# Packed edge tiles, filling products and unrolled steps in the two graph convolutions of a one-core graph network

### Which function is being tuned?

```python
def _gcn_conv(x, edge_index, W, b, num_nodes):
    src, dst = (edge_index[0], edge_index[1])
    loop = jnp.arange(num_nodes, dtype=src.dtype)
    src = jnp.concatenate([src, loop])
    dst = jnp.concatenate([dst, loop])
    deg = jax.ops.segment_sum(jnp.ones_like(dst, dtype=x.dtype), dst, num_segments=num_nodes)
    dis = jnp.where(deg > 0, jax.lax.rsqrt(jnp.maximum(deg, 1.0)), 0.0)
    norm = dis[src] * dis[dst]
    h = x @ W
    msg = h[src] * norm[:, None]
    out = jax.ops.segment_sum(msg, dst, num_segments=num_nodes)
    return out + b

z = _gcn_conv(x, edge_index, W1, b1, n)
z = _gcn_conv(z, edge_index, W2, b2, n)
z = jnp.where(z >= 0, z, prelu_a[None, :] * z)
```

### What does the change do?

The list is packed: the sorted edges stand without padding in 831 tiles. A tile that holds edges of several blocks is used in one step for each of them, so that there are 879 steps. Three tables, made in `combine_and_project`, give each step its block, its tile and its slot in the buffer. GpSimd gathers 831 tiles into a ring of 64 slots and waits by a count of products done; SyncE counts the tiles that have landed. In the first convolution ScalarE writes each step's key column (879 small copies), which the second uses again. TensorE loads the slot's offset into a register, makes the product, and three more products of 512 columns in bf16 into a bank that nothing reads. VectorE's and ScalarE's steps are written out without loops; TensorE keeps a loop of 22 steps a turn. The blocks go in reverse order.

```diff
-CUT_B = cut(1, 22)
+TB = -(-EDGES // P)
+UB = 22
+SB = TB + NB - 1
+CUT_B = Cut(1, 1, SB, TB, TB + 2, UB, SB // UB)
+RB = 64
...
-def gather_rows(pool, size, table, rows, records, s_pass, s_rows, s_used):
-    G, UN = size.G, size.UN
-    for u in range(size.NSUP):
-        s = u % UN
-        if u >= UN:
-            pool.wait_ge(s_used[s], u // UN)
-            pool.sem_inc(s_pass, 1)
-        for j in range(G):
-            pool.indirect_dma_start(
-                out=rows[s][:, j, :], out_offset=None, in_=table,
-                in_offset=bass.IndirectOffsetOnAxis(ap=records[:, u * G + j, 0:1], axis=0)).then_inc(s_rows[s], 16)
...
+def gather_tiles(pool, table, rows, records, s_pass, s_rows, s_out):
+    for t in range(TB):
+        s = t % RB
+        if t >= RB:
+            pool.wait_ge(s_out, t - RB + NB)
+            pool.sem_inc(s_pass, 1)
+        pool.indirect_dma_start(
+            out=rows[:, s * D:(s + 1) * D], out_offset=None, in_=table,
+            in_offset=bass.IndirectOffsetOnAxis(ap=records[:, t, 0:1], axis=0)).then_inc(s_rows[s], 16)
+
+def step_tables(nc, dve, ch, m, tmp):
+    v = nc.vector
+    count, block = tmp
+    one = m.ones_f[0:1, 0:1].to_broadcast([1, SB])
+    ch.step(v.tensor_tensor_scan(count[:], one, one, 0.0, ALU.mult, ALU.add))
+    ch.step(v.tensor_scalar(m.first_of[:], m.lane_row[:, 0:NB], float(P), None, ALU.mult))
+    ch.link(v.tensor_copy(block[:], m.etab_b[:]))
+    ch.step(v.tensor_scalar(m.etab_b[:], block[:], -1.0, float(NB - 1), ALU.mult, ALU.add))
+    ch.link(v.tensor_tensor(count[:], count[:], block[:], ALU.subtract))
+    ch.link(v.tensor_scalar_min(count[:], count[:], float(TB)))
+    ch.link(v.tensor_scalar(m.tile_b[:], count[:], -1.0, None, ALU.add))
+    ch.link(v.tensor_single_scalar(m.slot_b[:], m.tile_b[:], RB - 1, ALU.bitwise_and))
+    ch.link(v.tensor_single_scalar(m.slot_b[:], m.slot_b[:], D.bit_length() - 1, ALU.logical_shift_left))
...
         @block.tensor
         def _(pe):
-            with pe.Fori(0, STEPS) as i:
-                for s in range(UN):
-                    u, p = i * UN + s, s % 2
-                    pe.wait_ge(s_rows[s], (i + 1) * (16 * G))
-                    pe.wait_ge(s_hot, u + 1)
-                    pe.wait_ge(s_acc, i * UN + max(s - 1, 0))
-                    for j in range(G):
-                        ins = nc.tensor.matmul(ps_o[p][:], onehot[p][:, j, :], rows[s][:, j, :],
-                                               start=j == 0, stop=j == G - 1)
-                    ins.then_inc(s_used[s], 1)
+            def step(u, p):
+                slot = pe.value_load(m.slot_b[0:1, bass.ds(u, 1)], min_val=0, max_val=(RB - 1) * D)
+                pe.wait_ge(s_hot, u + 1)
+                wait(pe, s_acc, u - 1)
+                nc.tensor.matmul(ps_o[p][:], onehot[p][:], rows[:, bass.ds(slot, D)], start=True, stop=True).then_inc(s_out, 1)
+                for _ in range(FILL):
+                    nc.tensor.matmul(ps_idle[:], m.ident_h[:], still[:], start=True, stop=True)
...
+            with pe.Fori(1, ROUNDS) as i:
+                for s in range(UB):
+                    step(i * UB + s, s % 2)
...
+        if expand:
+            @block.scalar
+            def _(act):
+                act.wait_ge(s_key, 1)
+                def local(u):
+                    t = act.value_load(m.tile_b[0:1, bass.ds(u, 1)], min_val=0, max_val=TB - 1)
+                    nc.scalar.activation(m.local[:, bass.ds(u, 1)], key[:, bass.ds(t, 1)], ACT.Copy).then_inc(s_local, 1)
+                for u in range(SB):
+                    local(u)
...
         @block.vector
         def _(dve):
...
-            def hot(u, s):
-                v.tensor_scalar(onehot[s % 2][:, 0, :], m.lane_row[:], key[:, bass.ds(u, 1)], None, ALU.is_equal)\
-                    .then_inc(s_hot, 1)
+            def block_of(u):
+                return dve.value_load(m.block_b[0:1, bass.ds(u, 1)], min_val=0, max_val=NB - 1)
+            def hot(u, p, b):
+                if expand:
+                    dve.wait_ge(s_local, u + 1)
+                dve.wait_ge(s_tiles, b + (u + 1))
+                v.tensor_scalar(onehot[p][:], m.lane_row[:], m.first_of[:, bass.ds(b, 1)], m.local[:, bass.ds(u, 1)],
+                                ALU.add, ALU.is_equal).then_inc(s_hot, 1)
+            def add(u, p, b):
+                dve.wait_ge(s_out, u + 1)
                 wait(dve, s_acc, u)
                 acc = m.acc[:, bass.ds(b * D, D)]
...
-            body(0, True)
-            with dve.Fori(1, STEPS) as i:
-                body(i, False)
-            add(NSUP - 1, UN - 1, STEPS)
+            old, b = None, block_of(0)
+            for u in range(SB):
+                if u >= 2:
+                    dve.wait_ge(s_out, u - 1)
+                hot(u, u % 2, b)
+                new = block_of(u + 1) if u + 1 < SB else None
+                if u:
+                    add(u - 1, (u - 1) % 2, old)
+                old, b = b, new
+            add(SB - 1, (SB - 1) % 2, old)
```

More of the change, by code:

```diff
@@ L299, in rank_vector_engine @@
     ch.link(v.tensor_single_scalar(r.blk_i[:], key[:], 7, ALU.arith_shift_right))
-    ch.link(v.tensor_copy(r.blk[:], r.blk_i[:]))
+    if size.K > 1:
+        ch.link(v.tensor_copy(r.blk[:], r.blk_i[:]))
+    else:
+        ch.link(v.tensor_scalar(r.blk[:], r.blk_i[:], -1.0, float(NB - 1), ALU.mult, ALU.add))
     for k in range(NB):
@@ L308, in rank_vector_engine @@
                                  ALU.mult, ALU.add))
-    ch.link(v.tensor_scalar(r.sup_i[0:MB, :], r.cum[0:MB, EW:EW + 1], float(size.K - 1), None, ALU.add))
-    ch.link(v.tensor_single_scalar(r.sup_i[0:MB, :], r.sup_i[0:MB, :], size.K.bit_length() - 1, ALU.arith_shift_right))
-    v.tensor_copy(r.sups[0:MB, :], r.sup_i[0:MB, :]).then_inc(r.s_sups, 1)
+    if size.K > 1:
+        ch.link(v.tensor_scalar(r.sup_i[0:MB, :], r.cum[0:MB, EW:EW + 1], float(size.K - 1), None, ALU.add))
+        ch.link(v.tensor_single_scalar(r.sup_i[0:MB, :], r.sup_i[0:MB, :], size.K.bit_length() - 1, ALU.arith_shift_right))
+        v.tensor_copy(r.sups[0:MB, :], r.sup_i[0:MB, :]).then_inc(r.s_sups, 1)
+    else:
+        v.tensor_copy(r.sups[0:MB, :], r.cum[0:MB, EW:EW + 1]).then_inc(r.s_sups, 1)
     dve.wait_ge(r.s_base, nth + 1)
@@ L317, in rank_vector_engine @@
     v.tensor_copy(r.parts[0:MB, :], r.first[0:MB, :]).then_inc(r.s_first, 1)
-    ch.link(v.tensor_tensor(r.cum_lane[0:HB, :], r.ps_base[0:HB, :], r.sups[0:HB, :], ALU.add))
+    if size.K > 1:
+        ch.link(v.tensor_tensor(r.cum_lane[0:HB, :], r.ps_base[0:HB, :], r.sups[0:HB, :], ALU.add))
+    else:
+        ch.link(v.tensor_tensor(r.sup_i[0:HB, :], r.ps_base[0:HB, :], r.cum[0:HB, EW:EW + 1], ALU.add))
+        ch.link(v.tensor_single_scalar(r.sup_i[0:HB, :], r.sup_i[0:HB, :], P.bit_length() - 1, ALU.arith_shift_right))
+        ch.link(v.tensor_copy(r.cum_lane[0:HB, :], r.sup_i[0:HB, :]))
+        ch.link(v.scalar_tensor_tensor(r.cum_lane[0:HB, :], r.cum_lane[0:HB, :], 1.0, r.lane[0:HB, :], ALU.add, ALU.add))
     v.tensor_scalar(r.ends[0:HB, :], r.sup[0:HB, 0:CUT_B.NSUP], r.cum_lane[0:HB, 0:1], None, ALU.is_ge).then_inc(r.s_ends, 1)
@@ L818, in _ @@
             ch.end(1)
-def convolution(nc, m, stage, table):
+def gather_tiles(pool, table, rows, records, s_pass, s_rows, s_out):
[20 more added lines that the diff above has]
+    ch.link(v.tensor_single_scalar(m.slot_b[:], m.slot_b[:], D.bit_length() - 1, ALU.logical_shift_left))
@@ L823, in convolution @@
+STEP_LINKS = 9
+def convolution(nc, m, stage, table, expand):
     with ExitStack() as stack:
         cx = Ctx(nc, stack, stage, Arena(m.big, m.free, BIG))
[L825 to L828, removed]
+        rows = cx.sb("rows", [P, RB * D])
+        key = cx.sb("key", [P, TB])
+        onehot = [cx.sb(f"onehot{p}", [P, P]) for p in range(2)]
@@ L829, in convolution @@
         ps_o = [cx.pb(f"ps_o{p}", [P, D]) for p in range(2)]
+        ps_idle = cx.pb("ps_idle", [P, 512])
+        still = cx.sb("still", [P, 512], BF16)
+        FILL = 3
+        s_still = cx.sem("still")
         s_pass = cx.sem("pass")
[L831 to L835, removed]
+        s_rows = [cx.sem(f"rows_in{s}") for s in range(RB)]
@@ L836, in convolution @@
+        s_tiles = cx.sem("tiles")
+        s_key, s_local = cx.sem("key"), cx.sem("local")
+        s_hot, s_out, s_acc = cx.sem("hot"), cx.sem("out"), cx.sem("acc")
         block = stack.enter_context(nc.Block())
+        ROUNDS = SB // UB
+        REST = SB - ROUNDS * UB
         @block.gpsimd
         def _(pool):
-            gather_rows(pool, CUT_B, table, rows, m.records, s_pass, s_rows, s_used)
+            gather_tiles(pool, table, rows, m.records, s_pass, s_rows, s_out)
+        @block.sync
@@ L842, in _ @@
+        def _(sp):
+            sp.sem_inc(s_tiles, NB - 1)
+            with sp.Fori(0, TB // RB) as i:
+                for s in range(RB):
+                    sp.wait_ge(s_rows[s], (i + 1) * 16)
+                    sp.sem_inc(s_tiles, 1)
+            for s in range(TB % RB):
```

(66 more changed lines are left out.)

### Where does the old version spend its time?

How to read it: one execution, slowest core, us unless ns; L and a number is a source line. 1 busy time by engine, 2 the same in 40 slices (tenths; PEclk the granted TensorE clock), 3 DMA queues, 4 the chain that set the end, 5 groups by cost and what they waited for, 6 DMA issues and landing times. The chain is left out here.

```text
span 6159.4 us, 106941 instructions
## 1 busy us (share of the span) xinstructions
PE 4893.6 (79%) x22999; PEld 3373.0 (55%) x23000; DVE 3106.6 (50%) x9154; ACT 1767.9 (29%) x4052; POOL 4100.8 (67%) x4266
## 2 busy tenths in 40 slices
PE   5589978888887659999947887777688877773799
PEld 3433357777776649999933333333233333333798
DVE  7677755555554651111155555555455555547344
ACT  0037745555554225555520000000100000000454
POOL 5777767777776577777766777777577777752111
PEclk8889989999999559999976666666566666655899
DMA  6100034444447331111153333333533333344210
GB/s 204 45 1 1 1 86 108 108 108 107 107 108 91 135 102 45 38 37 37 35 173 98 105 105 105 105 105 105 115 105 105 105 105 105 105 82 155 71 35 25
DMA packets 302607, 541.21 MB, mean 88 GB/s; under 512 B 97036, under 2 KB 201706, under 8 KB 301841
## 3 DMA queue, kind: packets, MB, share of 16 engines
q0 software_dynamic: 184336, 395.71, 25.1%
q1 hardware_dynamic: 102880, 130.25, 6.4%
q10 hardware_dynamic: 15264, 13.90, 0.6%
HBM read 443.44 MB, written 97.84 MB: 88 GB/s over the span
## 5 line engine op out<-in xcount | busy, mean ns | idle before, releaser
L851 PE MATMUL conv_ps_o<-all_big 128*128 128x256 f32 x3520 | 1764.7, 613 | 508.1 <-DMA all_big<-table,all_big 269.4
L523 POOL DMA_INDIRECT all_big<-table,all_big x1760 | 1667.6, 947 | 608.5 <-issue 535.6
L851 PEld LDWEIGHTS conv_ps_o<-all_big 128*128 128x128 f32 x3520 | 789.0, 275 | 1483.5 <-DVE all_big L862 1124.6
L871 DVE TENSOR_TENSOR all_big<-all_big,conv_ps_o 128x256 f32 x1760 | 740.9, 421 | 1090.7 <-PE conv_ps_o L851 999.6
L538 POOL DMA_INDIRECT all_big<-table,all_big x928 | 884.7, 953 | 323.4 <-issue 252.7
L197 POOL DMA_INDIRECT list_b<-first_place_b x831 | 808.4, 973 | 318.6 <-issue 261.2
L670 ACT ACTIVATE all_big<-all_big 128x128 f32<-128x128 bf16 x928 | 493.9, 602 | 323.8 <-PE att_ps_o L624 323.4
L197 POOL DMA_INDIRECT list_a<-all_big x425 | 421.4, 991 | 179.8 <-issue 133.4
L862 DVE TENSOR_SCALAR all_big<-all_lane_row,all_big 128x128 f32<-128x128 f32 x1760 | 529.8, 301 | 15.0 <-issue 14.9
L624 PE MATMUL att_ps_o<-all_big 128*128 128x257 f32 x1856 | 482.7, 406 | 29.2 <-DVE all_big L785 27.8
L785 DVE SCALAR_TENSOR_TENSOR all_big<-all_big,att_ps_o 128x257 f32 x464 | 224.2, 483 | 374.9 <-ACT all_big L686 143.6
(11 more groups left out here) (356 smaller groups left out, 6315.4 us busy)
## 6 DMA issues: line engine op xcount, KB each, us to landing
all_big<-table,all_big POOLq DMA_INDIRECT x2688, 2.8
slots<-all_big SPq DMA_DIRECT2D x1, 13568.0 KB
ea_x<-slots SPq DMA_DIRECT2D x106, 128.0 KB
results<-ea_y ACTq DMA_DIRECT2D x106, 128.0 KB
list_b<-first_place_b POOLq DMA_INDIRECT x831, 2.1
table<-all_big SPq DMA_DIRECT2D x50, 256.0 KB
all_big<-in_e0w SPq DMA_DIRECT2D x1, 8192.0 KB
all_big<-in_e0w SPq DMA_DIRECT2D x2, 4096.0 KB, 16.9
```

The source lines that it names most:

```text
L523: pool.indirect_dma_start(out=rows[s][:, j, :], out_offset=None, in_=table, in_offset=bass.IndirectOffsetOnAxis(ap=records[:, u * G + j, 0 ...
L851: ins = nc.tensor.matmul(ps_o[p][:], onehot[p][:, j, :], rows[s][:, j, :], start=j == 0, stop=j == G - 1)
L871: v.tensor_tensor(acc, acc, ps_o[s % 2][:], ALU.add).then_inc(s_acc, 1)
```

### How fast was the old version?

| what | value |
|---|---|
| time before, median of 3 | 6158.31 us (6157.05 to 6158.65) |
| the profiled execution's own time | 6161.16 us |
| its span in the trace | 6159.4 us |
| PE (TensorE) busy | 4893.6 us, 79% |
| POOL (GpSimd) busy | 4100.8 us, 67% |
| DVE (VectorE) busy | 3106.6 us, 50% |
| ACT (ScalarE) busy | 1767.9 us, 29% |
| gathers of the convolutions (L523), first and last start | 3254.9 and 5504.5 us, 1760 of them |

### Did it help?

Run time went down by 2.3%.

The changed kernel takes 6015.99 us (6014.05 to 6017.03, 4 runs) against 6158.48 us: a ratio of 0.9766, 95% interval 0.9754 to 0.9777.

The account below looks back on a forecast made before the run. GpSimd's gathers were taken to bound both convolutions, with TensorE close behind; 6158 us less 2 x 50 for fewer gathers plus 4 for step tables gave about 6060 us, range 6033 to 6130 us.

Parts of the forecast that it names:

- the pace before, and the price of a gather: Both graph convolutions: GpSimd sets the pace, 1.25 us a gather; 49 fewer gathers save 61 us each, 122 us in all.
- one long wait of GpSimd: GpSimd's gathers before: the only long wait in 1760 gathers was put between the two stages.
- TensorE as the next limit: Convolution steps after: product, three fillers and loop turn take 1.18 to 1.22 us; a convolution saves only 26 to 61 us.
- a turn of TensorE's loop: TensorE's steps: adds something unpriced; weight load waited 80.4 us in 700 us, up to 2.2 us, partly hidden behind fillers.
- the middle of the forecast: Both convolutions: 50 us saved in each, entered in the sum as 2 x 50.
- the tails: Time behind each convolution's last gather: the forecast has no term for it.
- the rival: TensorE's clock stays low in the convolutions: 2.4 us a step, near 8200 us, or about 6250 for a tenth; slower 0.13.
- VectorE has room: Convolution steps: VectorE has only two operations of about 0.42 and 0.28 us a step, so it does not limit.
- the step tables: Stage ahead of the convolutions: small tables add up to 10 us of VectorE, mostly beside loads; 4 us in the sum.

### Why was the prediction wrong?

**The main cause.** The changed kernel goes at the pace of GpSimd's gathers, 1.25 us each, and makes 49 fewer in each of the two convolutions: their stretches shrank by 124.5 us of the 144.5 us that the span lost. With 98 gathers put back alone, the time rose from 6016.0 to 6140.3 us. What lets 831 gathers be the pace is VectorE's steps written out: with the packed list and VectorE's and ScalarE's steps in loops of 22 the kernel took 6224.1 us without fillers and 6212.6 us with them, slower than before by 1.1% and 0.8%; ScalarE works in the first convolution only, and the second was about as slow (1.29 us a step against 1.31). Packing and unrolling are worth 142 us together; packing without unrolling loses 50 to 67 us, and unrolling without packing gave 6162.4 us against 6162.7 us, nothing. The ring of 64 slots and the reversed order of the blocks were in every packed run and were not tried apart.

**Right: the pace before, and the price of a gather.** The forecast took 98 gathers of 1.25 us, 122 us, off the path that sets the end, if the steps keep up with 1.18 us. They keep up (mean 1.183 us), and the convolutions' stretches from first to last gather are 1039 and 1038 us, the 831 x 1.25 us of the forecast. (One reading was off without bearing on the sum: the 72.9 us that were taken for one long wait of GpSimd are two, 25.5 us ahead of the first gather and 47.3 us between the convolutions.)

**Wrong: TensorE as the next limit.** The forecast then held back part of the 122 us, because a product, three fillers and a loop turn would take TensorE 1.18 to 1.22 us. This is the step that failed. The changed kernel ran at the gathers' pace throughout, with no wait for a product beyond GpSimd's own 0.30 us of issue, and TensorE's product and three fillers start again after 1.07 to 1.08 us where nothing holds them up. The product was sized right (0.45 us, measured 0.43); a filler was put at up to 0.26 us, from a row that mixes products of 512 and 416 columns, and takes 0.21 us; and a turn of TensorE's loop, for which the sum left room, cannot be seen in the starts of VectorE's additions. The gathers saved 124.5 us where the middle of the forecast had 100.

**Left out: the tails.** This is the second step that failed: the term stood at nothing in the sum, and it is what took the time below the stated 6033 us: without it the kernel would have come out near 6037 us. In all 21 us came from behind the last gathers of the two convolutions (48.3 to 37.7 us, and 137.7 to 127.4 us). The last 26 of the 880 tiles read row 0 of the table 128 times each, and landed later and later, up to 16.4 us after issue instead of 2.8 us. The packed list has no such tiles. The trace before had the sign of it, a longest landing of 16.4 us beside a median of 2.8 us. When the padding alone was changed, to name scattered rows, the late landings were gone and the two tails shorter by 25.8 us together, but the time was 6155.0 us against 6157.2 us: the gathers of that build, in attention too, were 6 ns slower, which cost 11.6 us in the convolutions, and the first of them started 5.6 us later. So the tails are read from the traces, and no measured time confirms them by itself.

**Wrong: the rival.** The strongest way to a slower kernel was to be TensorE at its lower clock. Its condition did not come up: with the fillers the granted clock was 1.00 in the convolutions. Without fillers it was 0.73 to 0.80, and the time was 6015.2 us, the same. With loops and fillers the clock was 1.00, and the kernel was slower than before. Between the looped runs without and with fillers (clock 0.51 to 0.60, then 1.00) the ratio to the kernel before moved by 0.3%. The clock decides next to nothing here. Fillers at the lower level throughout, the rival's 2.4 us a step, were never measured.

**Wrong: VectorE has room.** The forecast counted 0.42 and 0.28 us a step for it. Start to start, VectorE's step takes 1.06 us in the kernel before where it is quick (5th percentile), 1.25 us in a packed loop and 1.13 us in packed steps written out, 0.45 to 0.57 us of it idle between the one-hot and the addition. Against the 1.18 us of the gathers the loop is too slow and the unrolled code has 0.05 us to spare. Each turn of the packed loop adds 1.2 us (the additions around it are 0.63 and 3.05 us apart instead of twice 1.25 us): (20 x 1.25 + 0.63 + 3.05) / 22 = 1.30 us a step, against a measured 1.31 with fillers. So the real way to a slower kernel was there, on the engine that was said to have room, and the unrolling that the forecast did not price is what closed it. That the forecast had the direction right is in this part luck.

The Trainium skill, Perfetto Trace Analysis, section "Summary: the profiler window per engine type", says that the profile of a VectorE instruction leaves out decoding and its place in the wait queue. The two operations of a step last 0.42 and 0.34 us in this case's trace, and the step 1.13 or 1.25 us, so there is hidden time; but most of it goes with the load of a block number between them, since the addition follows its one-hot after 0.29 us where that load is missing, and after 0.92 us (loop) or 0.79 us (written out) where it stands.

**Small: the step tables.** They were priced at up to 10 us of VectorE, 4 us in the sum; the first gather starts 1.6 us later.

### What carries over to other kernels?

When one engine's cost is taken away, ask of each other engine how often it can start its step, not how long its operations last: read start to start in a stretch where it was late, with its issue time, the loads into its registers and its loop turns. A change that asks for a faster step and makes the step's addressing dearer can lose until the loop is written out, and unrolling alone can then look worthless, so the parts are to be tried together. Padding that all names one row is not free (21 us here, by the traces), and it sits at the end, where nothing hides it.

### What was not expected of the hardware?

- A turn of VectorE's loop of 22 steps costs 1.2 us in the packed kernel with fillers (additions 0.63 and 3.05 us apart instead of twice 1.25); one more load of a block number a turn is in it. The Trainium skill, Advanced Engine Details and Errata, section "Control Flow Timing", gives a compare-and-branch about 108 ns; the turns measured here hold more than that branch, and which part of them is what was not measured.
- The same two operations cost 0.12 us less a step when the code is written out, with their addresses and wait values as constants (1.13 us), than in a loop that works them out from its register (1.25 us). With the padded list it was 0.87 against 1.06 us (5th percentiles).
- A load of a block number between the one-hot and the addition goes with 0.5 to 0.6 us of VectorE's step: 0.92 us from one to the other with it and 0.29 us without in the loop, 0.79 and 0.30 us in the written-out code.
- Gathers of one row by all 128 lanes, 26 in a row, land later and later, the last 14 of them 11.1 to 16.4 us after issue where others take 2.8 us, with the DMA engines busy for 0.81 of the stretch instead of 0.37.
- A saturated TensorE was not needed for speed: at a granted clock of 0.73 to 0.80 the time was 6015.2 us, at 1.00 it was 6016.0 us.
